# Larger gather rings filled in the edge-weight stages, table scatters moved into the projection stage, and VectorE work by four edge tiles in a message-passing kernel

**Profiler page.** One profiled execution on the slowest core, in us unless ns is written; L12 is line 12 of the kernel. 1 busy time (PEld: TensorE's weight loads), 2 busy tenths in 40 slices (PEclk: granted clock), 3 DMA queues, 4 the chain that ended last, 5 costly groups with the idle time before them and its releaser, 6 DMA issues. The chain is left out here.

```text
span 9868.8 us, 111181 instructions
## 1 busy us (share of the span) xinstructions
PE 7019.2 (71%) x31462; PEld 4417.5 (45%) x31462; DVE 5251.6 (53%) x12836; ACT 2740.6 (28%) x6151; POOL 3598.3 (36%) x3597
## 2 busy tenths in 40 slices
PE   6868575997686598499759739847457549847766
PEld 6833333443454465367545426524223235523344
DVE  7841675224888455501277655465389577643221
ACT  0122000222576133122244404312232224422211
POOL 3716574002375376210337637701100127700111
PEclk9989897998898688699979958868689879978878
DMA  4200332101475433044233333300000033310022
GB/s 109 68 6 13 95 105 66 38 29 62 138 204 141 114 104 86 28 139 169 77 112 108 96 103 115 100 3 15 29 1 0 27 112 100 104 25 5 7 67 80
DMA packets 439940, 740.63 MB, mean 75 GB/s; under 512 B 172477, under 2 KB 268699, under 8 KB 437425
## 3 DMA queue, kind: packets, MB, share of 16 engines
q0 software_dynamic: 182080, 437.26, 16.3%
q1 hardware_dynamic: 239123, 276.05, 8.9%
q10 hardware_dynamic: 18136, 20.19, 0.6%
HBM read 659.96 MB, written 72.93 MB: 74 GB/s over the span
## 5 line engine op out<-in xcount | busy, mean ns | idle before, releaser
L2448 POOL DMA_INDIRECT R<-table,edges x1248 | 1209.0, 969 | 612.9 <-issue 250.2
L2490 DVE TENSOR_TENSOR acc<-acc,PS 125x256 f32 (+4 forms) x2080 | 883.9, 425 | 915.4 <-PE PS L2512 678.6
L2448 POOL DMA_INDIRECT room<-table,edges x832 | 802.2, 964 | 463.8 <-PE PS L2512 279.5
L2511 PEld LDWEIGHTS PS<-TW,hot 128*125 128x125 f32 x3328 | 580.4, 200 | 772.3 <-DVE hot L2470 434.8
L2520 PE MATMUL PS<-iota_b,ident_b 128*128 128x500 bf16 x2160 | 853.4, 402 | 6.9 <-PEq L71 6.9
L2464 ACT ACTIVATE R<-R,TW 128x128 f32<-128x128 f32 (+1 forms) x1664 | 609.5, 419 | 419.5 <-DMA R<-table,edges 412.9
L2470 DVE TENSOR_TENSOR hot<-iota,edges 128x125 f32<-128x125 f32 x2496 | 708.6, 285 | 31.4 <-PEq L71 30.5
L2512 PE MATMUL PS<-R,hot 128*125 128x256 f32 x1664 | 602.7, 446 | 155.8 <-issue 74.6
L2511 PE MATMUL PS<-TW,hot 128*125 128x1 f32 (+3 forms) x3328 | 559.6, 239 | 199.9 <-ACT room L2464 75.2
L2268 PE MATMUL PS<-S,hotT 125*128 125x100 bf16 (+1 forms) x6240 | 343.1, 212 | 460.4 <-DVE hotT L2375 450.2
L2464 ACT ACTIVATE room<-room,TW 128x64 f32<-128x64 f32 x1664 | 477.8, 339 | 541.0 <-DMA room<-table,edges 537.5
(11 more groups left out here) (705 smaller groups left out, 13309.2 us busy)
## 6 DMA issues: line engine op xcount, KB each, us to landing
rowb<-slo_row SPq DMA_DIRECT2D x260, 250.0 KB
W<-in_L_ffn_W1p SPq DMA_DIRECT2D x32, 1024.0 KB
W<-in_L_ffn_W2p SPq DMA_DIRECT2D x32, 1024.0 KB
near<-dst_row SPq DMA_DIRECT2D x98, 256.0 KB
R<-table,edges POOLq DMA_INDIRECT x1248, 2.8
W<-in_L_ffn_w SPq DMA_DIRECT2D x16, 1024.0 KB
room<-table,edges POOLq DMA_INDIRECT x832, 2.8
hib<-hi_mask SPq DMA_DIRECT2D x260, 50.0 KB, 5.8
```

The source lines that it names most:

```text
L2448: pool.indirect_dma_start(self.R[:, u, 0:self.W], None, self.table[:, :], bass.IndirectOffsetOnAxis(ap=self.G.edges[:, g, 0:1], axis=0)).t ...
L2490: v.tensor_tensor(to, to, self.G.PS[0:P, k, 0:self.WH], ALU.add).then_inc(self.put, 1)
L2511: pe.matmul(self.G.PS[0:P, k, self.W:self.WH], self.hot[g % HOT][:, :], self.TW[:, g, :], start=True, stop=True)
```

**Old kernel.**

- median of three runs: 9869.89 us
- profiled execution, its own time: 9870.54 us
- its span: 9868.8 us
- TensorE, VectorE, ScalarE, GpSimd busy: 71%, 53%, 28%, 36%
- mean granted clock of TensorE: 0.858
- indirect gathers of rows (line 2448): 2496 in all, 0.96 us busy each

**Task.**

```python
def gat_layer(x, src, dst, W, a_src, a_dst, b, heads, out_ch, concat, n):
    h = (x @ W.T).reshape(n, heads, out_ch)
    alpha_src = jnp.sum(h * a_src, axis=-1)
    alpha_dst = jnp.sum(h * a_dst, axis=-1)
    e = jax.nn.leaky_relu(alpha_src[src] + alpha_dst[dst], NEG_SLOPE)
    m = jax.ops.segment_max(e, dst, num_segments=n)
    e = jnp.exp(e - m[dst])
    s = jax.ops.segment_sum(e, dst, num_segments=n)
    alpha = e / (s[dst] + 1e-16)
    out = jax.ops.segment_sum(alpha[:, :, None] * h[src], dst, num_segments=n)
...
# layer 1: 4 heads of 128, then 1 head of 256; layer 2: 4 x 64, then 1 x 256, with self-loops; layer 3: 4 x 64
```

**Modification.** Gather slots become 24, 32, 96, 76, 116 and 92. For the five attention layers x and xn are copied to DRAM while the projection runs ("park"), and their SBUF is used for slots. Slots that are "lent" are used once and then restored by DMA during the aggregation ("back"); the ring for later gathers is 24, 32, 48, 76, 68 and 44 slots. The 512-wide layer now has its first gathers in its weight stage too. The 25 scatters of destination scores move into the projection stage, on GpSimd, each behind its tile's scores; the four loads that read them back move to ScalarE's queue and two buffers of the weight stage are merged. One-hot matrices and VectorE's share of the scaling are made for four tiles by one instruction; the weights are copied behind the rows, so that one matrix product per tile covers both; the wide layer scales two heads on each of ScalarE and VectorE instead of three and one, and uses three pairs of PSUM banks.

```diff
-HOT, TB = 12, 4
+HB, TB = 3, 4
 NG = -(-((E + T * (EB * 128 - 1)) // (EB * 128)) // 8) * 8
...
-        dT = s.sb("dT", [TT, CT, 128, H]) if spare is None else spare[0:TT, CT:2 * CT, :].unsqueeze(3)
+        L = s.sb("L", [TT, CT, 128, H])
         d0 = s.sb("d0", [TT, CT, H])
-        Z, B = [s.sb(x, [TT, CT, H, 128]) for x in ("Z", "B")]
-        L = s.sb("L", [TT, CT, H, 128]) if spare is None else spare[0:TT, 0:CT, :].unsqueeze(2)
+        Z = s.sb("Z", [TT, CT, H, 128])
+        B = L[:, :, :, :].rearrange("p c q h -> p c h q")
         rowF, rowI = s.sb("rowF", [H, 2, ET]), s.sb("rowI", [H, 2, ET])
         sc = s.sb("sc", [TT, 2, CT, H])
         one, top, wide = s.sb("one", [TT, 1]), s.sb("top", [1, 1]), s.sb("wide", [TT, 1])
         got, got_hi = [[s.sem(f"{x}{j}") for j in range(RR)] for x in ("got", "got_hi")]
...
         with nc.Block() as block:
             @block.gpsimd
             def _(pool):
-                for t in range(T):
-                    pool.indirect_dma_start(fill[:, :], bass.IndirectOffsetOnAxis(ap=G.first_at[:, t:t + 1], axis=0),
-                                            AL[:, t, H:2 * H], None).then_inc(dmoved, 16)
-                pool.wait_ge(dmoved, 16 * T)
                 for g in range(CT):
                     pool.indirect_dma_start(d0[:, g, :], None, fill[:, :],
                                             bass.IndirectOffsetOnAxis(ap=G.tile_first[:, g:g + 1], axis=0)).then_inc(dgot, 16)
-                for g in range(CT):
-                    at = g * TT * 128
-                    pool.dma_start(dT[:, g, :, :], fill[at:at + TT * 128, :].rearrange("(t q) h -> t q h", t=TT)).then_inc(dload, 16)
-                if sums:
-                    for g in range(sums.slots):
-                        sums.gather(pool, g)
+                for g in range(sums.slots):
+                    sums.gather(pool, g)
 
             @block.sync
             def _(sp):
...
 
             @block.scalar
             def _(act):
+                for g in range(CT):
+                    at = g * TT * 128
+                    act.dma_start(L[:, g, :, :], fill[at:at + TT * 128, :].rearrange("(t q) h -> t q h", t=TT)).then_inc(dload, 16)
                 for n in range(1, NQ, 2) if H > 1 else []:
                     act.wait_ge(got[(n // 2) % RR], 16 * (n // 2 // RR + 1))
                     if n >= 3:
...
                     ins.then_inc(tail, 1)
                 else:
-                    v.tensor_tensor(flat(Z), flat(Z), flat(B), ALU.subtract).then_inc(tail, 1)
+                    v.tensor_tensor(Z[:, :, :, :], Z[:, :, :, :], B, ALU.subtract).then_inc(tail, 1)
 
 
 class EdgeSums:
 
 
-    def __init__(self, G, s, table, W, H, TW, acc, slots, room=None):
-        self.G, self.table, self.W, self.H, self.TW, self.acc, self.slots = G, table, W, H, TW, acc, slots
+    def __init__(self, G, s, table, W, H, TW, acc, slots, rooms=(), lent=()):
+        self.G, self.table, self.W, self.H, self.TW, self.acc = G, table, W, H, TW, acc
         self.HT = TW.shape[2] if H else 0
         self.WH = W + self.HT
         self.wide = self.WH > 512
-        self.banks = 2 if self.wide else 5
+        self.banks = 3 if self.wide else 5
         self.C = W // H if H else W
-        self.split = 0 if H == 1 else 1 if self.wide else H // 2
-        width = self.WH if self.wide else W
-        if room is None:
-            self.R = s.sb("R", [128, slots, width])
-        else:
-            self.R = room[:, 0:slots * width].rearrange("p (u w) -> p u w", u=slots)
-        self.hot = [s.sb(f"hot{j}", [128, P]) for j in range(HOT)]
-        self.got = [s.sem(f"got{j}") for j in range(slots)]
+        self.split = 0 if H <= 1 else H // 2
+        four = TB * self.WH
+        self.units = [room[:, i * four:(i + 1) * four].rearrange("p (u w) -> p u w", u=TB)
+                      for room in list(lent) + list(rooms) for i in range(room.shape[1] // four)]
+        self.lent = TB * sum(room.shape[1] // four for room in lent)
+        for i in range(slots // TB):
+            self.units.append(s.sb(f"R{i}", [128, TB, self.WH]))
+        self.slots = TB * len(self.units)
+        self.hot = [s.sb(f"hot{j}", [128, TB, P]) for j in range(HB)]
+        self.got = [s.sem(f"got{j}") for j in range(self.slots)]
         self.summed, self.put, self.hot_done, self.tails, self.low, self.high = [s.sem("edge_" + x) for x in (
             "summed", "put", "hot", "tails", "low", "high")]
 
+    def at(self, g):
...
+    def row(self, g):
+        u = self.at(g)[0]
+        return self.units[u // TB][:, u % TB, :]
+
+    def free(self, eng, g):
+        if g >= self.slots:
+            eng.wait_ge(self.summed, g - (self.slots - self.lent) + 1)
+
     def gather(self, pool, g):
-        u = g % self.slots
-        if g >= self.slots:
-            pool.wait_ge(self.summed, g - self.slots + 1)
-        pool.indirect_dma_start(self.R[:, u, 0:self.W], None, self.table[:, :],
-                                bass.IndirectOffsetOnAxis(ap=self.G.edges[:, g, 0:1], axis=0)).then_inc(self.got[u], 16)
+        self.free(pool, g)
+        pool.indirect_dma_start(self.row(g)[:, 0:self.W], None, self.table[:, :],
+                                bass.IndirectOffsetOnAxis(ap=self.G.edges[:, g, 0:1], axis=0)).then_inc(self.got[self.at(g)[0]], 16)
 
     def landed(self, eng, g):
-        eng.wait_ge(self.got[g % self.slots], 16 * (g // self.slots + 1))
+        u, turn = self.at(g)
+        eng.wait_ge(self.got[u], 16 * (turn + 1))
 
     def scalar(self, act, g):
         if not self.H:
             return
-        u, W, C = g % self.slots, self.W, self.C
-        if self.wide and g % TB == 0:
-            if g >= self.slots:
-                act.wait_ge(self.summed, g + TB - self.slots)
-            act.activation(self.R[:, u:u + TB, W:self.WH], self.TW[:, g:g + TB, :], ACT.Copy).then_inc(self.tails, 1)
+        r, C = self.row(g), self.C
         self.landed(act, g)
         for h in range(self.split, self.H):
-            ins = act.activation(self.R[:, u, h * C:(h + 1) * C], self.R[:, u, h * C:(h + 1) * C], ACT.Copy, scale=self.TW[:, g, h:h + 1])
+            ins = act.activation(r[:, h * C:(h + 1) * C], r[:, h * C:(h + 1) * C], ACT.Copy, scale=self.TW[:, g, h:h + 1])
         ins.then_inc(self.high, 1)
 
-    def one_hot(self, v, g):
-        if g >= HOT:
-            v.wait_ge(self.summed, g - HOT + 1)
-        v.tensor_tensor(self.hot[g % HOT][:, :], self.G.iota[:, :], self.G.edges[:, g, 2:3].bitcast(F32).to_broadcast([128, P]),
+    def one_hots(self, v, b):
+        if b >= HB:
+            v.wait_ge(self.summed, (b - HB + 1) * TB)
+        v.tensor_tensor(self.hot[b % HB][:, :, :], self.G.iota[:, :].unsqueeze(1).to_broadcast([128, TB, P]),
+                        self.G.edges[:, b * TB:(b + 1) * TB, 2:3].bitcast(F32).to_broadcast([128, TB, P]),
                         ALU.is_equal).then_inc(self.hot_done, 1)
 
-    def scale(self, v, g):
-        if self.split:
-            self.landed(v, g)
-            r = self.R[:, g % self.slots, 0:self.split * self.C].rearrange("p (h c) -> p h c", h=self.split)
-            v.tensor_tensor(r, r, self.TW[:, g, 0:self.split].unsqueeze(2).to_broadcast([128, self.split, self.C]), ALU.mult).then_inc(self.low, 1)
+    def scale(self, v, b):
+        if not self.H:
+            return
+        g, n = b * TB, self.split
+        four = self.units[self.at(g)[0] // TB]
+        self.free(v, g + TB - 1)
+        v.tensor_copy(four[:, :, self.W:self.WH], self.TW[:, g:g + TB, :]).then_inc(self.tails, 1)
+        if n:
+            for j in range(TB):
+                self.landed(v, g + j)
+            r = four[:, :, 0:n * self.C].rearrange("p t (h c) -> p t h c", h=n)
+            v.tensor_tensor(r, r, self.TW[:, g:g + TB, 0:n].unsqueeze(3).to_broadcast([128, TB, n, self.C]), ALU.mult).then_inc(self.low, 1)
...
             v.tensor_tensor(to, to, self.G.PS[0:P, k, 0:self.WH], ALU.add).then_inc(self.put, 1)
 
     def tensor(self, pe, g):
-        u, k, half = g % self.slots, g % self.banks, self.WH // 2
-        pe.wait_ge(self.hot_done, g + 1)
+        r, k, half, b = self.row(g), g % self.banks, self.WH // 2, g // TB
+        hot = self.hot[b % HB][:, g % TB, :]
+        pe.wait_ge(self.hot_done, b + 1)
         if self.H:
-            if self.wide:
-                pe.wait_ge(self.tails, g // TB + 1)
+            pe.wait_ge(self.tails, b + 1)
             pe.wait_ge(self.high, g + 1)
         if self.split:
-            pe.wait_ge(self.low, g + 1)
+            pe.wait_ge(self.low, b + 1)
         if not self.H:
             self.landed(pe, g)
         if g >= self.banks:
             pe.wait_ge(self.put, g - self.banks + 1)
         if self.wide:
             for a in range(2):
-                mm = pe.matmul(self.G.PS[0:P, 2 * k + a, 0:half], self.hot[g % HOT][:, :], self.R[:, u, a * half:(a + 1) * half],
-                               start=True, stop=True)
```

(110 more changed lines are left out.)

**Predicted.** GpSimd's gathers were taken to bound the aggregations. A gain of 220 us less 155 us of costs (105 for parking and scatters, 50 for gathers beside the weight stage) saved 65 us: 9805 us, 80% between 9720 and 9880 us.

**Effect.** The kernel needs nearly the same time, 0.26% more.

The changed kernel took 9897.19 us, the kernel before 9870.33 us (medians of 14 runs each): a ratio of 1.0026, 95% interval 1.0018 to 1.0035. The time forecast was 9805 us, in a range of 9720 to 9880 us. The profiled execution has a span of 9903.7 us.

A forecast was written before the change was run, and what follows sets the result against it.

The forecast's parts named there:

- the gain of the aggregations: Attention aggregations: extra slots save 1.25 us each, about 340 us together; about 220 us left after waiting for lent slots.
- the price of gathers beside the weight stage: Weight stages: 272 more gathers slow them by about 0.2 us per gather, costing about 50 us.
- parking and scatters: Projection stages: copies to DRAM and 25 scatters delay three layers by 25 to 35 us, two by 10: about 105 us.
- Gathers set the pace of the aggregations: Aggregations: GpSimd issues 32 gathers per 40 us, 1.25 us each, so cheaper VectorE work by itself buys little.
- The wait for lent slots: Aggregations with lent slots: first reuse waits until 49 tiles are summed, taking back about 40 us in each of three layers.
- The way it could end slower: Projections cost 50 us each and gathers slow weight stages by 0.3 us each: about 9905 us; slower had chance 0.11.

**Why the prediction was wrong.**

The change issues 272 more gathers beside the weight computation instead of in the aggregations. That works: it shortens the five aggregations by 181 us. But it lengthens the weight loops by 103 us, since their loads of rows and masks share the DMA engines with the gathers' bytes; 57% of the gain is given back. **This is the main cause of the measured outcome.** It was shown twice: with the 272 gathers issued later the loops fell from 820.5 to 717.2 us (717.5 before the change), and with all gathers in place but a quarter of their bytes they fell to 710.5 us. What is left, 78 us, does not pay for the rest: 29 us for the scatters and 23 us for parking in the projections, 12 us in the tails, and aggregations that are 37 to 42 us longer than before the change when the early gathers are taken out, mostly because long VectorE instructions hold up the gathers. With 2 us in the plain layer the sum is the 25 us of loss in the traces; the medians differ by 27 us.

Against the forecast, which saved 65 us, the stages came out 90 us worse. The steps that failed are two terms of the sum: the gain of the aggregations (220 us forecast, 145 measured) and the price of gathers beside the weight stage (50 us forecast, 103 measured). Tails and plain layer, put at nothing, took 14 us. The third cost, parking and scatters, was put 52 us too high and hid part of the miss.

**Gathers set the pace of the aggregations: right.** In late windows of 40 us GpSimd is busy for 30.25 us both before and after, while VectorE's busy time fell from 26.2 to 24.5 us, and nothing was gained by that. In the last third of these stages, save in the wide layer, gathers are only 4 to 11 tiles ahead of the sums, before and after. With the ring sizes of before and the cheaper VectorE work the kernel took 9957.9 us. In the 512-wide layer it was right before the change and no longer after it, as shown below.

**The gain of the aggregations, 220 us forecast: mis-sized by 75 us.** The step counted each of the 272 extra slots as one gather of 1.25 us saved, 340 us, less 40 us of waiting for lent slots in three layers. Against the kernel before the aggregations gained 145 us. Two parts of this miss, 40 and 29 us, are shown.

- The four-tile instructions stretch the gathers. With tile-by-tile work the distance of gathers fell by 0.02 to 0.04 us in four layers, which shortened their aggregations by 40 us. A gather that starts while a four-tile one-hot is under way becomes longer by what is left of it, less 0.13 us: 1.44 us in place of 0.96 at the start of one. The step took the distance, 1.25 us where these layers had 1.27, as a constant of GpSimd; it depends on what VectorE does beside it.
- In the wide layer more early gathers cannot be cashed in, because with them the gathers no longer set the pace. Its aggregation shortened by 11 us where 40 us were counted. Counted every 50 tiles from the 16th on, the gathers are all 32 slots ahead of the sums, the whole ring; in the kernel before they were 7 to 11 tiles ahead, of 24 slots. Windows of that layer, the kernel before first, then the changed kernel:

```profile
3000.00:3100.00 100.00, 83.57 (x307) 51.60 (x308) 83.05 (x232) 77.68 (x255) 76.59 (x77) 1.00 0.71 203
```

```profile
3000.00:3100.00 100.00, 74.57 (x310) 52.13 (x311) 86.55 (x136) 53.08 (x155) 76.52 (x78) 1.00 0.71 204
...
3122.00:3160.00 38.00, 28.75 (x121) 19.89 (x119) 32.52 (x51) 4.17 (x12) 1.06 (x1) 1.00 0.21 34
```

VectorE is busy for 86.55 of 100 us, and after the last gather it works on for 38 us, 32.5 of them busy, where 13 us remained before. A copy of 0.2 us per four tiles moved from it to ScalarE brought 8 us, with the gathers still 32 slots ahead. The number of gathers was not the limit of that stage any more, but the work behind them, VectorE's above all.

**The wait for lent slots, 40 us each in three layers: right.** The first gather into a reused slot starts 46.3, 46.1 and 50.7 us into the stage; the first gather of these stages started 5.8, 5.8 and 6.7 us into them before the change, so 40 to 44 us were added.

**Parking and scatters, 105 us forecast: 53 us measured.** The forecast took 201 GB/s as the speed of a copy of 3.1 MB (3.2 million bytes). That was the mean of a 10 us window in which the copy ran for only half the time; its packets lie between 7925.3 and 7933.0 us of the trace before, which is about 420 GB/s. In layer 3 parking moved twice as much in 17.8 us where the forecast had 31 us. Of the 53 us, 29 come with the scatters alone, the ring sizes of before kept, and 23 with parking, all of it in layers 2a and 3 (about 12 us each); in the long projection of the wide layer it cost nothing. How it costs is seen in layer 3: in the trace of the changed kernel VectorE waits for a store of the table, which stands behind the parking copies in the same queue.

```profile
7982.65 0.17 DVE L2667 COPY AL<-PS 125x8 f32<-125x8 f32 x1 [17.44 <-DMA table<-B]
```

The reading that an average over a window is a rate failed here.

**Gathers beside the weight stage, 50 us forecast: 103 us measured.** The step read the price from VectorE's busy time in a single pair of windows of the last weight stage, 6.41 of 10 us with eight gathers and 9.87 us without, and made 0.2 us per gather of it. The pair itself gives twice that: (9.87 - 6.41) / 8 = 0.43 us, and 272 gathers at 0.43 us are 118 us. With that term the sum would have been 220 less 223, no gain. It was a wrong division and not a wrong mechanism. Measured over whole loops it is 0.38 us per gather (103.3 / 272), and 0.76 us in the wide layer (24.3 / 32), whose rows have twice the bytes. The loss can also be read in GB/s: in the one-head layer 2b the loop runs at 139 GB/s without gathers and at 203 GB/s with them, and gathers alone run at 103 to 106 GB/s in an aggregation. Windows of 10 us in that loop, kernel before, with and without gathers:

```profile
5840.00:5850.00 10.00, 3.10 (x73) 2.48 (x73) 3.98 (x18) 0.00 (x0) 7.56 (x9) 0.50 0.79 203
5880.00:5890.00 10.00, 4.16 (x104) 3.27 (x100) 6.09 (x27) 0.00 (x0) 0.00 (x0) 0.50 0.49 139
```

203 less 105 leaves 98 GB/s for a loop that takes 139: it runs at 0.70 of its speed. TensorE's 73 instructions against 104 say the same. Since a gather takes 1.26 us, it costs the loop about 0.37 us by this estimate (1.26 x 0.295), close to the 0.38 us measured. The Trainium skill, DMA: Bandwidth & Descriptors, "Issuing engines are not separate DMA queues", says that transfers started by SyncE, ScalarE or GpSimd all run on the same 16 DMA engines and interleave; the two windows agree, in that the loop slows down when GpSimd's gathers run.

**Tails, not forecast: 12 us.** They are longer in the two four-head layers that take a maximum per target, 5.2 and 5.8 us each, and stayed so in every run, whatever the slots and gathers. These are the layers whose last VectorE steps now read a buffer with the heads interleaved. That this is the reason was not tried by itself.

**The way it could end slower** put 50 us on each projection and 0.3 us on each of the 272 gathers, and came to 9905 us. For five projections that adds up to 250 and 82 us against a gain of 220, so to 9982 us; 9905 us needs 50 us in three of them and 10 us in two. The time is close to the one measured by luck: no projection grew by more than 23.3 us.

**What to carry to other kernels.**

Before work is moved beside another stage, add up the bytes per microsecond of both; the engine may be idle while the DMA engines are not. Here a gather worth 1.27 us in one stage cost 0.38 us in the other, and smaller costs ate the rest. Divide what a window loses by the number of events in that window before it becomes a price. Take a transfer's rate from a window that lies inside the transfer, and give each stage its own limiter: once the gathers fill the whole ring, earlier gathers no longer shorten the stage. Making the instructions of an engine that sets no pace longer is not free either, if they hold up the engine that does.

**What the runs showed of the hardware.**

- An indirect gather of GpSimd takes 0.95 us, but 1.44 us when it starts just behind a 0.67 us VectorE instruction with two inputs in SBUF. The length added was what was left of the VectorE instruction less 0.12 to 0.13 us, in 221 gathers of one trace; in 14 others, which started within 0.04 us of it, the gather kept its length and the VectorE instruction took 0.71 to 0.75 us. With all VectorE work done tile by tile (one-hots of 0.28 us) no gather of the aggregations took more than 1.1 us. The Trainium skill, SBUF — State Buffer, "Who interferes with whom", says that a VectorE instruction with two SBUF inputs contends with a GpSimd instruction that reads SBUF, and that the order of issue decides which of the two waits. The trace agrees by these 221 and 14 gathers, which take their row numbers from SBUF. The plain layer makes the same one-hots, but its stage grew by 2.2 us alone (531.2 to 533.4 us): only 11 of its 415 recorded gathers were longer than 1.1 us, against 47 of 320 and 52 of 300 in the one-head layers.
- TensorE's granted clock in the last layer's weight loop was 0.61, against 0.80 before, with 99 us of busy time against 80 us for the same instructions, while the engine stood idle for longer between them. In the same layer's aggregation it was 0.92 against 0.97. The clock is not what lengthened the loops: in the loop of the one-head layer 2b it was 0.50 with and without the extra gathers, and that loop still went from 139.6 to 171.7 us. In the aggregation the gathers set the time.
